# First attention of a four-part Trainium2 kernel: a quarter of the double row maxima computed in the first half, and the maximum rows passed through DRAM

## The chip, the cores and the metric

One core of a Trainium2 chip runs the whole program. The metric is the device time of one execution in microseconds (us), the median over a few executions. The profile describes one execution, taken by the hardware profiler.

## The reference, cut to what matters

Four stages run on 4096 tokens of width 256 (4 sequences of 1024): a first attention and, on the same normalised input, a gating network with experts; then a second attention and a ternary network. Only the first two matter here.

```python
q = _split(lora_linear(x, Wq, bq, Bq, Aq))    # (4, 16 heads, 1024, 16)
k = _split(lora_linear(x, Wk, bk, Bk, Ak))
v = _split(lora_linear(x, Wv, bv, Bv, Av))
scores = jnp.einsum('bhqd,bhkd->bhqk', q, k) * SCALE
attn = jax.nn.softmax(scores, axis=-1)
out = jnp.einsum('bhqk,bhkd->bhqd', attn, v)
```

The softmax is taken with the exact maximum of each query's row subtracted, so the kernel computes all scores twice: once to find the maxima, and once, transposed and with the negated maximum added, for the exponential.

## The kernel before

**The first half** (`first_half`, plan in `first_half_plan`) walks over 8 chunks of 512 tokens. In each chunk 32 experts are run. Expert e takes an "up" step (`mm3`, lines 107 to 109: three matmuls of 128x512 into one PSUM bank), a relu and a square on ScalarE (L490, L496), and a "down" step (L596: eight matmul instructions of 128x128), whose four quarters VectorE scales and adds to an accumulator (L797). Between the experts stand the small steps of the next chunk: turning the tokens, gate and latent, queries and keys ("qk", which go to the DRAM tensor `qk_parts`), values, the shared expert, and VectorE's routing steps ("groups", "chosen", "eight", "weigh", at experts 9, 12, 15 and 18). At experts 1, 3 and 5 come the tail steps of the chunk before. The plan is one list; each engine walks through it in order and runs its own part of each step. `Psum.take` hands each step a bank: the small steps go round banks 0 to 2, "up" round 3 to 5, "down" round 6 and 7. A step waits until the bank's previous user has been read out.

**A double maximum** ("max", n) is one of 512. Unit u = n // 32 is one sequence and one group of four heads. `max_matmuls` (L167) runs two matmuls of 48 rows, each 512 columns wide, into a pair of banks: 128 queries of two heads against 512 keys. The 48 rows are 16 dimensions in three parts of the split precision. `take_max` (L176) reduces the 128x1024 pair to two columns on VectorE. After 16 of them `join_max` (L186) combines the halves, "rows" turns the 16 columns into 16 rows on TensorE (L193), `split_rows` (L203, L205) writes them as a high and a low part, and `store_rows` (L215) issues four small DMAs on the queue of SyncE (SP) that put them as rows 48 and 49 of each half into the query tile `qs`. Against them the key tile `ks` has two rows of ones, so a score matmul of 50 rows gives the score less its maximum.

**The first attention** (`first_attention`, plan in `first_attention_plan`) has 16 units of 16 steps i; each i has two slots j. In a slot stand, in this order on TensorE: what `ahead` hands out (a maximum, now and then "rows"), two score matmuls (L1043), and eight matmuls (L1056, "pv") that apply the weights of the slot before. ScalarE takes two exponentials of 128x512 (L1007). The scores go round three banks (4 to 6), two banks a slot, and a score step asks for both its banks before it issues either matmul. The maxima take turns on two pairs, banks 0 to 3, together with "rows", "one", "two" and "three" (L1066, L1072, L1078), the output side of the attention; bank 7 gathers the output. At the end of eight steps stand 16 pv matmuls in one slot, and ScalarE copies the bank out (L1019). `ahead(slot)` hands out 1 maximum a slot once the start is over; the maxima run up to some 24 slots ahead of the scores that need them.

Before, 13 maxima stand in chunk 8 of the first half (every second expert from 7 on) and 6 around the last steps of the half; `BEGUN` is 19. The other 493 stand in the first attention. Queries and keys of a unit are loaded once, into one of three pairs of tiles, by 18 DMAs (`load_unit`, L140 and L142: six of 128 KB, twelve of 64 KB). Units 0 and 1 are loaded in chunk 8 ("ahead"), the later ones two units ahead. All of these DMAs are on SP's queue, which works through its part of the plan in order too and stops at every wait.

Of the kernel before, what the change touches and what calls it, by code (L numbers as in the profile page):

```python
# [7 lines left out]
F32 = mybir.dt.float32  # L8
# [116 lines left out]
BEGUN = 19  # L125
# [34 lines left out]
def max_matmuls(e, w, P, s, M, qs, ks):  # L160
    n = s[1]
    u, half, j, t, h = n // 32, n // 16 % 2, n // 8 % 2, n // 2 % 4, n % 2
    w.wait_ge(M["q_in"][u % 3][half], 96 * (u // 3 + 1))
    w.wait_ge(M["k_in"][u % 3], 96 * (u // 3 + 1))
# [14 lines left out]
def join_max(e, w, P, s, M):  # L179
    n = s[1]  # L180
    w.wait_ge(*P.emptied(("max", 16 * n + 15)))
    if n >= 4:

        w.wait_ge(*P.filled(("rows", n - 3)))
# [11 lines left out]
def split_rows(e, w, P, s, M):  # L196
# [3 lines left out]
    if n >= 2:  # L200
        u = (n - 2) // 2
        w.wait_ge(M["rows_in"][u % 3][n % 2], 64 * (u // 3 + 1))
# [5 lines left out]
def store_rows(e, w, P, s, M, qs):  # L208
    n = s[1]
    i, h = n // 2 % 3, n % 2  # L210
    w.wait_ge(*P.emptied(s))
    for a in range(2):
        for r in range(2):
            dst = qs[i][64 * a + KS + r:64 * a + KS + r + 1, h, :, :]
            e.dma_start(dst.rearrange("a p (t q) -> a (p t) q", q=128).bitcast(F32),  # L215
                        M["n2"][n % 2][8 * a:8 * a + 8, r, :].bitcast(F32)).then_inc(M["rows_in"][i][h], 16)


def first_half_plan():
# [15 lines left out]
    begin = range(7, E, 2)  # L235
    tail = {1: [("tail_turn",)], 3: [("mix", 0)], 5: [("mix", 1)]}
    for c in range(NCH):
# [3 lines left out]
        for e in range(E):  # L241
# [10 lines left out]
            if c == NCH - 1 and e in begin:  # L252
                p.append(("max", begin.index(e)))
# [3 lines left out]
    def maximum(n):  # L257
        x = len(begin) + n
        return [("max", x), ("both", 0)] if x == 15 else [("max", x)]
# [4 lines left out]
    p += [("mix", last, 0), ("mix_up", last, 1, 0)] + maximum(3)  # L264
    p += [("rows", 0)] + maximum(4)
    p += [("mix_up", last, 1, 1)] + maximum(5)
# [3 lines left out]
def first_half(nc, block, A, M, X):  # L270
    with ExitStack() as ctx:
# [41 lines left out]
        small = n_max = 0  # L313
        in_chunk = sum(s[0] == "max" for s in plan[:plan.index(("down", NCH - 1, E - 1))])
        for s in plan:
            if s[0] == "max":
                x = 6 * (n_max % 2) if s[1] >= in_chunk else 0
                P.take(s, x, x + 1)
                n_max += 1
            elif s[0] == "rows":  # L320
                P.take(s, 4)
# [6 lines left out]
            elif s[0] in ("w_lora", "turn", "gate", "gate_turn", "latent", "qk", "values", "shared", "tail_turn", "mix"):  # L328
                P.take(s, small % 3)
# [25 lines left out]
        def sync(e):  # L355
            w = Waits(e)
            for s in plan:
# [40 lines left out]
                elif k == "ahead":  # L398
# [11 lines left out]
                    load_ones(e, M["one"], M["ks"][c], M["ones_in"])  # L410
                    if c == 1:
                        w.wait_ge(*P.filled(("turn", NCH - 1, 1)))
                        for i in range(4):
                            load_values(e, X, 0, i, M["v0"][i], M["v0_in"])
                elif k == "rows":
                    store_rows(e, w, P, s, M, M["qs"])
# [104 lines left out]
        def tensor(e):  # L521
# [19 lines left out]
            for s in plan:  # L541
# [81 lines left out]
                elif k == "max":  # L623
                    max_matmuls(e, w, P, s, M, M["qs"], M["ks"])
# [205 lines left out]
def first_attention_plan():  # L830
# [4 lines left out]
    p = [("load_v", 0)]  # L835
    late, emitted = [], BEGUN

    def ahead(slot):
        nonlocal emitted
# [3 lines left out]
        n = min(slot + 24, BEGUN + 1 + slot * 10 // 8, 32 * units)  # L843
        while emitted < n:
            out.append(("max", emitted))
            emitted += 1
            if emitted % 16 == 0:
                out.append(("both", emitted // 16 - 1))
                late.append((slot + (2 if slot < 16 else 3), ("rows", emitted // 16 - 1)))
# [4 lines left out]
    for i in range(16 * units):  # L854
        u, h, c = i // 16, i // 8 % 2, i % 8
        if (h, c) == (0, 1) and u + 2 < units:
            p.append(("load", u + 2))
# [26 lines left out]
def first_attention(nc, block, A, M, X):  # L884
    with ExitStack() as ctx:
# [39 lines left out]
        xb = [sb(f"xb{i}", [128, 256]) for i in range(3)]  # L925
# [5 lines left out]
        xb_in = [sem(f"xb_in{i}") for i in range(3)]  # L931
        raw_in, gate_set, size_ready, thr_ready, rounded = (
            sem("raw_in"), sem("gate_set"), sem("size"), sem("thr"), sem("rounded"))
        ones_in = [M["ones_in"], M["ones_in"], sem("ones_in2")]
        pv_done, rc_ready, s2_ready, x1_ready = sem("pv"), sem("rc"), sem("s2"), sem("x1")

        def sync(e):
# [3 lines left out]
            load_ones(e, M["one"], ks[2], ones_in[2])  # L941
            for s in plan:
                k, n = s[0], s[-1]
                if k == "load":
                    i = n % 3
                    if n >= 3:
                        w.wait_ge(*P.filled(("score", 16 * (n - 3) + 15, 1, 1)))
                    load_unit(e, X, n, qs[i], ks[i], q_in[i], k_in[i])
                elif s[:2] == ("weights", "load"):
# [9 lines left out]
                elif k == "rows":  # L959
                    store_rows(e, w, P, s, M, qs)  # L960
                elif k == "one":
                    w.wait_ge(x1_ready, n - 2)
                    e.dma_start(xb[n % 3][:, :], A["x"][n * 128:(n + 1) * 128, :]).then_inc(xb_in[n % 3], 16)

        def pool(e):
# [7 lines left out]
            for s in plan:  # L973
# [13 lines left out]
                if k == "three":  # L987
# [4 lines left out]
                    w.wait_ge(xb_in[n % 3], 16 * (n // 3 + 1))  # L992
                    e.tensor_tensor(gx, s2[n % 2][:, :], xb[n % 3][:, :], ALU.add).then_inc(x1_ready, 1)
# [28 lines left out]
        def tensor(e):  # L1022
            w = Waits(e)
            for s in plan:
# [4 lines left out]
                if k == "max":  # L1029
                    max_matmuls(e, w, P, s, M, qs, ks)  # L1030
                elif k == "rows":
                    turn_rows(e, w, P, s, M)
                elif k == "score":
                    i, j = s[1], s[2]
                    u, h, c = i // 16, i // 8 % 2, i % 8
                    w.wait_ge(ones_in[u % 3], 32 if u % 3 == 2 else 64)
                    w.wait_ge(rows_in[u % 3][h], 64 * (u // 3 + 1))
                    w.wait_ge(k_in[u % 3], 96 * (u // 3 + 1))
# [1147 lines left out]
```

## Time and profile before

| | |
|---|---|
| median of 3 executions | 3143.11 us (3139.87 to 3151.77) |
| profiled execution, first to last instruction | 3149.4 us |
| its own device time | not listed apart from the three executions; the span is 2.4 us under the longest of them |
| first half | up to about 678 us |
| first attention | about 678 to 1451 us |
| remaining stages | to the end |
| busy over the span | PE 96%, DVE 67%, ACT 59%, POOL 32% |

A busy PE is one that has a matmul in flight; matmuls overlap, so a share near 100% doesn't mean that no more fits in. The granted clock of TensorE is at its full 2.4 GHz almost throughout. The lines of the trace below give start times in us from the first instruction. PEld is the load of weights, which runs beside the matmuls. Where a wait is given, the name behind the arrow is what ended it.

### The profile page before, as it was taken

How to read it: one execution, taken by the hardware profiler on the slowest of the kernel's cores; microseconds unless marked ns; L12 is line 12 of the kernel's file. 1: busy time of each engine (PE TensorE's matmuls, PEld its weight loads, DVE VectorE, ACT ScalarE, POOL GpSimd, SP SyncE). 2: the span in 40 equal slices, each digit the busy share in tenths (PEclk: the TensorE clock that was granted, in tenths of full speed). 3: DMA queues.
4: the chain of work that ended last, by engine and by line, in shares of the span. 5: the costliest groups of instructions: out<-in, count | busy, mean ns of one | idle time of the engine just before them, and what ended most of it. 6: DMA issues, size and time to landing. Idle time of an engine off the chain costs nothing. (4 is left out here: it accounts for less than half of the span.)

```text
span 3149.4 us, 66407 instructions
## 1 busy us (share of the span) xinstructions
PE 3012.4 (96%) x23638; PEld 2264.0 (72%) x23638; DVE 2118.6 (67%) x5888; ACT 1863.2 (59%) x4638; POOL 1017.1 (32%) x1627
## 2 busy tenths in 40 slices
PE   7999999999999999997988999999999999999998
PEld 5888888853444444434877888788887888788886
DVE  5666666678989989975655555655556555555556
ACT  4666666647877778773445555455554555455553
POOL 0000000001100000001016666576656666566663
PEclk9999999989999999998999999999999999999999
DMA  4111111232333232103224444344443444244432
GB/s 150 50 48 48 48 48 41 60 68 44 69 50 64 35 75 45 30 9 116 83 69 110 99 101 94 103 122 101 94 107 93 114 103 95 67 114 105 102 87 68
DMA packets 296707, 246.35 MB, mean 78 GB/s; under 512 B 149180, under 2 KB 231740, under 8 KB 296252
## 3 DMA queue, kind: packets, MB, share of 16 engines
q1 hardware_dynamic: 296380, 242.11, 31.7%
q8 instruction: 191, 3.13, 0.4%
q14 instruction: 136, 1.11, 0.1%
HBM read 100.71 MB, written 44.04 MB: 46 GB/s over the span
## 5 line engine op out<-in xcount | busy, mean ns | idle before, releaser
L1838 ACT ACTIVATE b_pp<-b_pp,b_nm 128x192 f32<-128x192 f32 (+2 forms) x1024 | 472.8, 463 | 447.6 <-DVE b_nm L2005 366.1
L1007 ACT ACTIVATE a_pt<-ps 128x512 f32<-128x512 f32 x1024 | 556.1, 595 | 178.9 <-PE ps L1043 177.9
L176 DVE TENSOR_REDUCE mx<-ps 128x2 f32<-128x1024 f32 x512 | 622.3, 1224 | 58.6 <-PE ps L167 44.0
L1808 POOL TENSOR_SCALAR b_pp<-b_pp,b_rc 128x192 f32<-128x192 f32 x960 | 389.2, 428 | 383.9 <-DVE b_rc L2014 383.9
L2026 DVE COPY b_pt<-ps 128x384 f32<-128x384 f32 (+2 forms) x336 | 182.1, 556 | 316.7 <-PE ps L1927 301.4
L2005 DVE CUSTOM_DVE_ANT_0 b_pp<-ps,b_mk 128x192 f32<-128x192 f32 x960 | 276.3, 354 | 136.8 <-PE ps L1906 136.8
L797 DVE SCALAR_TENSOR_TENSOR f_yac<-ps,f_cw,f_yac 128x128 f32<-128x128 f32 x992 | 278.1, 344 | 125.3 <-PE ps L596 123.0
L596 PEld LDWEIGHTS ps<-w,f_sq 128*128 128x128 f32 x2048 | 265.2, 191 | 26.5 <-issue 6.0
L596 PE MATMUL ps<-w,f_sq 128*128 128x128 f32 x2048 | 270.2, 275 | 0.3
L1961 PE MATMUL ps<-b_wo,b_oT 128*128 128x256 f32 x1024 | 241.6, 380 | 3.7 <-ACT b_vv L1831 3.7
L1056 PE MATMUL ps<-a_pt,a_v 128*32 128x256 f32 x3072 | 242.0, 395 | 0.0
L1927 PE MATMUL ps<-ident,b_pp 128*128 128x128 f32 x1440 | 234.2, 273 | 2.7 <-DVE b_qp L1983 2.5
L990 POOL TENSOR_TENSOR a_s<-a_s,g 128x256 f32<-128x256 f32 x32 | 23.4, 731 | 573.5 <-DVE a_s L1114 573.5
L1906 PE MATMUL ps<-b_kp,b_qp 64*128 64x192 f32 x1920 | 189.9, 337 | 19.5 <-ACT b_vv L1831 11.6
L1961 PEld LDWEIGHTS ps<-b_wo,b_oT 128*128 128x128 f32 x1024 | 185.3, 190 | 25.3 <-ACT b_vv L1831 4.4
L1927 PEld LDWEIGHTS ps<-ident,b_pp 128*128 128x128 f32 x1440 | 177.7, 141 | 34.3 <-issue 3.7
L490 ACT ACTIVATE rl<-ps 128x512 f32<-128x512 f32 x256 | 151.8, 593 | 79.8 <-PE ps L109 75.4
L1906 PEld LDWEIGHTS ps<-b_kp,b_qp 64*128 64x128 f32 x1920 | 154.9, 188 | 58.1 <-issue 58.1
L1831 ACT ACTIVATE b_vv<-ps 128x256 f32<-128x256 f32 x256 | 97.6, 381 | 166.0 <-PE ps L109 165.8
L1980 DVE TENSOR_TENSOR b_qf<-ps,xt 128x512 f32<-128x512 f32 x256 | 174.5, 682 | 29.7 <-PE ps L109 29.7
L1838 ACT ACTIVATION_READ_ACCUMULATOR b_pp<-b_pp,b_nm 128x1 f32 x1024 | 191.2, 187 | 0.0
L1953 PE MATMUL ps<-b_pt,b_vv 128*64 128x128 f32 x960 | 189.3, 279 | 0.0
(282 smaller groups left out, 7332.8 us busy)
## 6 DMA issues: line engine op xcount, KB each, us to landing
b_rt<-b_qf SPq DMA_DIRECT2D x1024, 64.0 KB, 2.0
qk_parts<-f_aa SPq DMA_DIRECT2D x32, 512.0 KB, 2.7
v_rows<-f_va_ SPq DMA_DIRECT2D x16, 512.0 KB, 2.8
rl<-in_W1qT SPq DMA_DIRECT2D x64, 128.0 KB, 2.6
rl<-in_W1kT SPq DMA_DIRECT2D x64, 128.0 KB, 2.7
rl<-in_W1vT SPq DMA_DIRECT2D x32, 256.0 KB, 3.2
b_wo<-in_W1oT SPq DMA_DIRECT2D x16, 512.0 KB, 4.2
b_vs<-b_vv SPq DMA_DIRECT2D x60, 128.0 KB, 2.9
```

The costliest lines, as they stand in the source:

```text
L176: e.tensor_reduce(M["mx"][kh % 3][:, :, jt, h], P.pair(s), AX.X, ALU.max, negate=True).then_inc(P.free_sem(s), 1)
L596: m = e.matmul(P.ap(s)[:, i * 128:(i + 1) * 128], sq[d % 4][:, i * 128:(i + 1) * 128], M["w2"][:, s[2], :], start=True, stop=True)
L797: m = e.scalar_tensor_tensor(out=o, in0=src, scalar=by, in1=o, op0=ALU.mult, op1=ALU.add)
L1007: e.activation(pt[(4 * i + 2 * j + a) % 12][:, :], P.ap((*s, a)), ACT.Exp).then_inc(P.free_sem((*s, a)), 1)
L1056: m = e.matmul(P.ap(group)[32 * j:32 * j + 32, x], vs[b % 2][c][:, 4 * g + j, :], pt[(4 * i + j) % 12][:, x], start=c == half == 0, stop=c ...
L1808: m = e.tensor_scalar(x, x, r[:, 2 * u + h:2 * u + h + 1], 1.0, ALU.mult, ALU.mult)
L1838: e.activation(x, x, ACT.Exp, bias=nm[n % 4][:, c:c + 1], scale=-1.0, accum_out=sm[n % 4][:, c:c + 1]).then_inc(exp_done, 1)
L1906: m = e.matmul(scores(u, h), q[r, d:d + 128], kk[r, d:d + 192], start=True, stop=True)
L1927: m = e.transpose(P.ap(f)[:, c * 128:(c + 1) * 128], pp[n % 3][:, at:at + 128], ident[:, :])
L1953: e.matmul(o1, v[:, i + u, right + 64:right + 128], y[:, 2, :], start=u == 0, stop=False)
L1961: m = e.matmul(P.ap(s)[:, 0:256], oT[:, n % 2 * 4 + c, t * 128:(t + 1) * 128], wo[n % 2][:, c, :], start=c == 0, stop=c == 3)
L2005: m = e.tensor_tensor_reduce(out=weights(n, u, h), in0=scores(u, h), in1=mask, scale=-0.125, scalar=3e38, op0=ALU.add, op1=ALU.min, accum_ ...
```

## The change

- 128 of the 512 maxima now come before the first attention: 122 in chunks 2 to 8, 6 at the end of the half as before. `maxima_of_chunks` places them from expert 8 of chunk 2 on, at two out of three experts; a unit's load is issued 8 experts before its first maximum. In chunk 8 the last stands at expert 18, and 13 of them fall in this chunk. Six "rows" steps stand in the chunks and one in chunk 8 (rows 0 to 6); row 7 comes in slot 2 of the attention.
- From the first of these loads on, "max" has banks 0 and 1, the small steps and "rows" banks 2 and 5, and "up" banks 3 and 4.
- The maxima read tiles of their own (`qm`, `km`; a second pair from unit 5 on, in `w1b`), and the scores read `qs` and `ks`, of which there are two pairs in place of three. So each unit is loaded twice: once for its maxima and once for its scores.
- Maximum rows go to a DRAM tensor `nm` by one DMA of 16 KB, and from there into `qs` by two DMAs of 8 KB, after a wait for the first.
- In the attention no maximum stands in the first slots; from slot 6 on there are 4 in 5 slots.
- `xb` has two buffers in place of three. The scratch space of the software DMA is set to 1024.

```diff
-BEGUN = 19
+BEGUN = 128
+AT_END = 6
+def max_buffer(u):
+    return int(u > 4 and u % 2 == 1)
+def max_loads(u):
+    return sum(max_buffer(v) == max_buffer(u) for v in range(u + 1))
...
+def load_max(e, X, M, u):
+    i = max_buffer(u)
+    load_unit(e, X, u, M["qm"][i], M["km"][i], M["qm_in"][i], M["km_in"][i])
+def max_matmuls(e, w, P, s, M):
...
-        m = e.matmul(P.pair(s)[:, a, :], qs[u % 3][r, half, j, t * 128:(t + 1) * 128],
-                     ks[u % 3][r, j, h * CH:(h + 1) * CH], start=True, stop=True)
+        m = e.matmul(P.pair(s)[:, a, :], M["qm"][i][r, half, j, t * 128:(t + 1) * 128],
+                     M["km"][i][r, j, h * CH:(h + 1) * CH], start=True, stop=True)
...
 def split_rows(e, w, P, s, M):
...
-        w.wait_ge(M["rows_in"][u % 3][n % 2], 64 * (u // 3 + 1))
+        w.wait_ge(M["rows_out"][n % 2], 16 * (n // 2))
...
+def store_rows(e, w, P, s, X, M):
     w.wait_ge(*P.emptied(s))
+    e.dma_start(X["nm"][n].rearrange("r p t -> p r t"), M["n2"][n % 2][:, :, :].bitcast(F32)).then_inc(M["rows_out"][n % 2], 16)
+def load_rows(e, w, X, M, n):
+    u, h = n // 2, n % 2
+    w.wait_ge(M["rows_out"][h], 16 * (u + 1))
     for a in range(2):
+        dst = M["qs"][u % 2][64 * a + KS:64 * a + KX, h, :, :].rearrange("r j t -> r (j t)")
+        e.dma_start(dst.bitcast(F32), X["nm"][n, :, 8 * a:8 * a + 8, :].rearrange(
+            "r p t -> r (p t)")).then_inc(M["rows_in"][u % 2][h], 16)
+def maxima_of_chunks():
+    at, x = {}, E
+    for u in range(BEGUN // 32):
+        at.setdefault(x, []).append(("load_max", u))
+        x += 8
+        for k in range(32):
+            n = 32 * u + k
+            if n >= BEGUN - AT_END:
+                break
+            y = x + k * 3 // 2
+            at.setdefault(y, []).append(("max", n))
+            if k % 16 == 15:
+                at[y].append(("both", n // 16))
+                at.setdefault(y + 3, []).append(("rows", n // 16))
+        x = y + 1
...
             if e + 2 < E:
                 p.append(("up", c, e + 2))
-            if c == NCH - 1 and e in begin:
-                p.append(("max", begin.index(e)))
+            p += begun_at.get((c, e), [])
             p.append(("down", c, e))
...
+    p += [("mix_up", last, 1, 1)] + maximum(5) + [("load_max", BEGUN // 32)]
...
+            elif s[0] in ("w_lora", "turn", "gate", "gate_turn", "latent", "qk", "values", "shared", "tail_turn", "mix", "rows"):
+                P.take(s, (2, 5)[small % 2] if beside else small % 3)
                 small += 1
             elif s[0] == "up":
-                P.take(s, 3 + (s[1] * E + s[2]) % 3)
+                P.take(s, 3 + (s[1] * E + s[2]) % (2 if beside else 3))
...
+                    for h in range(2):
+                        load_rows(e, w, X, M, 2 * c + h)
...
+                elif k == "load_max":
+                    if c:
+                        w.wait_ge(*P.filled(("max", 32 * c - 1)))
+                    else:
+                        for i in range(2):
+                            w.wait_ge(aa_out[i], 16 * 4)
+                    load_max(e, X, M, c)
...
-    p = [("load_v", 0)]
-    late, emitted = [], BEGUN
+    p = [("load_v", 0), ("load_max", BEGUN // 32 + 1)]
+    late, emitted, loaded, turned = [(2, ("rows", BEGUN // 16 - 1))], BEGUN, 2, BEGUN // 16 - 1
...
-        n = min(slot + 24, BEGUN + 1 + slot * 10 // 8, 32 * units)
+        n = min(BEGUN + max(0, slot - 6) * 4 // 5, 32 * units)
...
+            if emitted % 32 == 0 and emitted // 32 + 1 < units:
+                out.append(("load_max", emitted // 32 + 1))
...
+        if (h, c) == (0, 1) and 1 <= u < units - 1:
+            p.append(("load", u + 1))
+            loaded = u + 2
+            p += [("load_rows", n) for n in range(2 * u + 2, min(turned, 2 * u + 4))]
...
                 if k == "load":
-                    i = n % 3
-                    if n >= 3:
-                        w.wait_ge(*P.filled(("score", 16 * (n - 3) + 15, 1, 1)))
+                    i = n % 2
+                    w.wait_ge(*P.filled(("score", 16 * (n - 2) + 15, 1, 1)))
...
                 elif k == "one":
-                    w.wait_ge(x1_ready, n - 2)
+                    w.wait_ge(x1_ready, n - 1)
```

## Rows read from the trace of the kernel before

**Rows 1.** The page: span, busy time of each engine, and the group of maxima (busy us, mean ns).

```profile
span 3149.4 us, 66407 instructions
...
PE 3012.4 (96%) x23638; PEld 2264.0 (72%) x23638; DVE 2118.6 (67%) x5888; ACT 1863.2 (59%) x4638; POOL 1017.1 (32%) x1627
...
L176 DVE TENSOR_REDUCE mx<-ps 128x2 f32<-128x1024 f32 x512 | 622.3, 1224 | 58.6 <-PE ps L167 44.0
```

**Rows 2.** Busy time by stage: PE, PEld, DVE, ACT, POOL, PEclk, DMA share, GB/s.

```profile
309.60:334.10 24.50, 24.50 (x159) 21.90 (x157) 21.90 (x109) 16.29 (x26) 0.00 (x0) 1.00 0.17 66
617.46:657.32 39.86, 39.86 (x253) 31.78 (x252) 35.55 (x94) 25.48 (x42) 0.00 (x0) 1.00 0.39 68
678.00:703.50 25.50, 22.73 (x120) 8.02 (x120) 15.32 (x13) 14.06 (x25) 0.31 (x3) 0.53 0.54 105
704.00:1403.00 699.00, 665.27 (x5994) 291.30 (x5990) 633.49 (x665) 536.71 (x986) 57.89 (x58) 0.99 0.26 47
```

**Rows 3.** Timeline, first half (start us, us, engine, line; [idle before <-releaser]).

```profile
562.04 0.48 PE L107 MATMUL ps<-f_xlh,w1b_h 128*128 128x512 f32 x1
...
563.64 0.48 PE L107 MATMUL ps<-f_xlh,w1b_h 128*128 128x512 f32 x1
...
620.85 0.49 PE L167 MATMUL ps<-xl,xh 48*128 48x512 f32 x2
...
643.74 0.50 PE L167 MATMUL ps<-xl,xh 48*128 48x512 f32 x2
...
644.17 1.16 PE L596 MATMUL ps<-w,f_sq 128*128 128x128 f32 x8
...
659.01 0.50 PE L167 MATMUL ps<-xl,xh 48*128 48x512 f32 x2
```

**Rows 4.** Timeline, first attention, slots with a maximum each.

```profile
1376.09 0.50 PE L167 MATMUL ps<-xl,xh 48*128 48x512 f32 x2
...
1376.42 0.42 PE L1043 MATMUL ps<-w1b_h,w1b_l 50*128 50x512 f32 x2
...
1376.77 0.64 PE L1056 MATMUL ps<-a_pt,a_v 128*32 128x256 f32 x8
...
1377.34 0.51 PE L167 MATMUL ps<-xl,xh 48*128 48x512 f32 x2
...
1380.58 0.64 PE L1056 MATMUL ps<-a_pt,a_v 128*32 128x256 f32 x8
```

**Rows 5.** Timeline, first attention, the last slots, which hold no maximum.

```profile
1405.73 0.64 PE L1056 MATMUL ps<-a_pt,a_v 128*32 128x256 f32 x8
...
1406.61 0.51 PE L1043 MATMUL ps<-xh,xl 50*128 50x512 f32 x2 [0.24 <-ACT a_pt L1007]
...
1407.11 1.08 ACT L1007 ACTIVATE a_pt<-ps 128x512 f32<-128x512 f32 x2 [0.16 <-PE ps L1043]
...
1414.70 1.07 PE L1056 MATMUL ps<-a_pt,a_v 128*32 128x256 f32 x16
```

**Rows 6.** Waits: PEld in the first attention, then the SP queue from 600 us.

```profile
PEld ps L167 <- DVE mx L176: 37.4, 93, 1.0
...
SPq L215 <- DVE n L205: 504.3, 32, 33.9
```

**Rows 7.** Timeline, a slot with a transposition (L1072): with a maximum, then without.

```profile
932.71 0.64 PE L1056 MATMUL ps<-a_pt,a_v 128*32 128x256 f32 x8
...
934.59 0.64 PE L1056 MATMUL ps<-a_pt,a_v 128*32 128x256 f32 x8
...
1421.60 0.64 PE L1056 MATMUL ps<-a_pt,a_v 128*32 128x256 f32 x8
...
1422.97 0.64 PE L1056 MATMUL ps<-a_pt,a_v 128*32 128x256 f32 x8
```

**Rows 8.** Timeline at the start of the first attention: PE idle, and twelve DMA issues.

```profile
680.62 0.79 PE L1043 MATMUL ps<-xh,xl 50*128 50x512 f32 x2 [2.11 <-ACT a_pt L1007]
...
683.85 5.56 SPq L142 DMA_DIRECT2D w1b_h<-qk_parts  x12
```

More of the change, by code:

```diff
@@ L181, in join_max @@
     w.wait_ge(*P.emptied(("max", 16 * n + 15)))
-    if n >= 4:
+    if ("rows", n - 3) in P.at:
         w.wait_ge(*P.filled(("rows", n - 3)))
@@ L233, in first_half_plan @@
             26: [("shared", 2)], 28: [("values", 1)], 30: [("shared", 3)]}
-    begin = range(7, E, 2)
+    begun_at = maxima_of_chunks()
     tail = {1: [("tail_turn",)], 3: [("mix", 0)], 5: [("mix", 1)]}
@@ L257, in maximum @@
     def maximum(n):
-        x = len(begin) + n
-        return [("max", x), ("both", 0)] if x == 15 else [("max", x)]
+        x = BEGUN - AT_END + n
+        return [("max", x), ("both", x // 16)] if x % 16 == 15 else [("max", x)]
     p += [("mix_up", last, 0, 0)] + maximum(0)
@@ L263, in first_half_plan @@
     p += [("mix_up", last, 0, 1), ("mix_end", last, 0)] + maximum(2)
-    p += [("mix", last, 0), ("mix_up", last, 1, 0)] + maximum(3)
-    p += [("rows", 0)] + maximum(4)
-    p += [("mix_up", last, 1, 1)] + maximum(5)
+    p += [("mix", last, 0), ("mix_up", last, 1, 0)] + maximum(3) + maximum(4)
+    p += [("mix_up", last, 1, 1)] + maximum(5) + [("load_max", BEGUN // 32)]
     return p + [("mix_end", last, 1), ("mix", last, 1)]
@@ L312, in first_half @@
         P = M["banks"].stage()
-        small = n_max = 0
-        in_chunk = sum(s[0] == "max" for s in plan[:plan.index(("down", NCH - 1, E - 1))])
+        small, beside = 0, False
         for s in plan:
+            if s == ("load_max", 0):
+                beside = True
             if s[0] == "max":
-                x = 6 * (n_max % 2) if s[1] >= in_chunk else 0
+                x = 6 * (s[1] % 2) if s[1] >= BEGUN - AT_END else 0
                 P.take(s, x, x + 1)
-                n_max += 1
-            elif s[0] == "rows":
-                P.take(s, 4)
             elif s[0] == "mix_up":
@@ L842, in ahead @@
             out.append(late.pop(0)[1])
-        n = min(slot + 24, BEGUN + 1 + slot * 10 // 8, 32 * units)
+            turned += 1
+            if turned <= 2 * loaded:
+                out.append(("load_rows", turned - 1))
+        n = min(BEGUN + max(0, slot - 6) * 4 // 5, 32 * units)
         while emitted < n:
@@ L848, in ahead @@
                 out.append(("both", emitted // 16 - 1))
-                late.append((slot + (2 if slot < 16 else 3), ("rows", emitted // 16 - 1)))
+                late.append((slot + 3, ("rows", emitted // 16 - 1)))
+            if emitted % 32 == 0 and emitted // 32 + 1 < units:
+                out.append(("load_max", emitted // 32 + 1))
         return out
@@ L924, in first_attention @@
         s2 = [sb(f"s2{i}", [128, 256]) for i in range(2)]
-        xb = [sb(f"xb{i}", [128, 256]) for i in range(3)]
+        xb = [sb(f"xb{i}", [128, 256]) for i in range(2)]
         raw, ones = sb("raw", [128, 2, FF]), sb("ones", [128, 128])
@@ L930, in first_attention @@
         v_in = [[M["v0_in"], sem("v0_in")], [sem(f"v1_in{i}") for i in range(2)]]
-        xb_in = [sem(f"xb_in{i}") for i in range(3)]
+        xb_in = [sem(f"xb_in{i}") for i in range(2)]
         raw_in, gate_set, size_ready, thr_ready, rounded = (
             sem("raw_in"), sem("gate_set"), sem("size"), sem("thr"), sem("rounded"))
-        ones_in = [M["ones_in"], M["ones_in"], sem("ones_in2")]
         pv_done, rc_ready, s2_ready, x1_ready = sem("pv"), sem("rc"), sem("s2"), sem("x1")
@@ L940, in sync @@
                 w.wait_ge(*done)
-            load_ones(e, M["one"], ks[2], ones_in[2])
             for s in plan:
@@ L2066, in build @@
             "xl": sb("xl", [128, 2, L], FR),
[L2067 to L2069 removed]
+            "q_in": [[ctx.enter_context(nc.semaphore(f"q_in{i}{h}")) for h in range(2)] for i in range(2)],
+            "k_in": [ctx.enter_context(nc.semaphore(f"k_in{i}")) for i in range(2)],
+            "qm_in": [[ctx.enter_context(nc.semaphore(f"qm_in{i}{h}")) for h in range(2)] for i in range(2)],
+            "km_in": [ctx.enter_context(nc.semaphore(f"km_in{i}")) for i in range(2)],
+            "rows_in": [[ctx.enter_context(nc.semaphore(f"rows_in{i}{h}")) for h in range(2)] for i in range(2)],
+            "rows_out": [ctx.enter_context(nc.semaphore(f"rows_out{h}")) for h in range(2)],
             "rl": [sb(f"rl{i}", [128, CH]) for i in range(2)],
```

67 lines of the change are left out of this document (33 added, 34 removed).

## The prediction

> **What bounds the kernel now.** I read the page first, then the busy times by stage, then the timelines of one expert step and of one slot, and last the waits. The page [rows 1] names PE as the busiest engine, with VectorE far behind over the whole span. By stage [rows 2] it looks different: in the first attention (704 to 1403 us) VectorE is busy 633.5 of 699 us, 91%, PE 665.3. The maxima are the reason: a reduce takes 1224 ns [rows 1], and a slot holds one. The reader is to see in this row that two engines are nearly full and to ask which of them would let a slot end sooner.
>
> The timelines answer that. In a slot with a maximum [rows 4] PE starts the maximum at 1376.09, the scores 0.33 us later, the pv matmuls 0.35 us after these, and the next maximum 0.57 us on: 1.25 us of PE with no gap, beside 1.22 us of VectorE. Three such slots take 1380.58 - 1376.77 = 3.81 us, 1.27 us each. In the last slots of the stage no maximum is left [rows 5]: seven of them take 1414.70 - 1405.73 = 8.97 us, **1.28 us each**. So a slot from which the maximum is gone is not shorter. What holds it there is a ring of ScalarE and PE: the scores wait for ScalarE (the idle 0.24 us in the row), ScalarE starts 0.50 us after the scores, its two exponentials take 1.08 us, and since a score step wants both of its banks out of three, it can be issued only when the first of the two exponentials (0.54 us) of the slot before is done. 0.50 + 0.54 + 0.24 = 1.28. VectorE's busy time in that stretch has no part in it.
>
> VectorE costs time only where PE waits for it. That is in slots that hold something beside the maximum: in a slot with a transposition [rows 7] 934.59 - 932.71 = 1.88 us with a maximum, and 1422.97 - 1421.60 = 1.37 us without. PE's weight loads waited for the maxima's reduce 37.4 us in 93 cases in the whole stage [rows 6].
>
> In the first half PE is full: 39.86 of 39.86 us and 24.50 of 24.50 us in two stretches [rows 2]. An expert step without small steps lasts 563.64 - 562.04 = 1.60 us [rows 3], and VectorE has room on the average. Whatever is put on PE there lengthens the half.
>
> **Part 1: 109 maxima go into chunks 2 to 7.** Of the 122 in the chunks, 13 stand in chunk 8, where 13 stood before, and the six at the end stay. The price of one is in the rows of chunk 8: from the maximum at 620.85 to the one at 659.01 are ten pairs of expert steps with one maximum a pair, 38.16 us, 3.82 a pair; less two steps of 1.60 this is **0.62 us** a maximum [rows 3]. It is not VectorE's doing, since from 617.46 to 657.32 VectorE is busy 35.55 of 39.86 us and PE all of it [rows 2]. 109 x 0.62 = 67.6 us. In the attention a maximum takes 0.33 us of PE up to the scores [rows 4]; here 0.43 us pass from its start to that of the down step (643.74 to 644.17) [rows 3], and the rest is lost before and behind it. The two prices, 0.33 and 0.62, are the ends for this term; I take 0.62, because it was measured at the very place.
> The Trainium skill has a rule that speaks against the move (TensorEngine Tiling (Array Packing), Key Properties): a change of the tiling mode drains TensorE. A maximum of 48 rows stands beside scores of 50 in the attention, and between full 128-row matmuls in the chunks. By the price in the attention's row the term would be 109 x 0.33 = 36 us; by a rule of two more changes of mode for each it is the larger one, and the rows of chunk 8 agree with it.
>
> **Part 2: what VectorE can't take in the chunks.** Experts 9 to 19 of a chunk carry the routing; there VectorE is busy 21.9 of 24.5 us [rows 2]. Eleven steps get some 7 maxima: VectorE 21.9 + 7 x 1.22 = 30.4, PE 24.5 + 7 x 0.62 = 28.8. VectorE is over by 1.6 us in each of six chunks, and with a single pair of banks for the maxima PE can't run ahead of it. 6 x 1.6 = 10 us; ends 0 (gaps before a unit's load fall into such a stretch, and lags are made up) and 30 us (three times as much, if each of some four coupled waits in a stretch costs 1.2 us). Two "up" banks in place of three: three "up" steps stand in a row at a chunk's start and the third now waits for the first relu; some 0.3 us x 6 = 2 us, between 0 and 5. Elsewhere a bank's reader has an expert step of 1.60 us more than it needs, so nothing. Seven row turns in place of one, with 0.3 us of PE each: 2 us. **First half: + 82 us.**
>
> **Part 3: DMAs.** A unit is loaded twice: 16 x 18 more issues, twelve of which take 5.56 us [rows 8], 0.46 each, so 133 us more of SP's time. SP waits 504.3 us for the rows from 600 us on [rows 6], so that is covered. A load takes 8.3 us of issuing and some microseconds to land; eight expert steps give at least 8 x 1.60 = 12.8 us and mostly more, because small steps stand between: 0, at worst 3 us for each of four units. While SP issues for 8 us, the stores of queries and keys behind it are late; their buffers have a slack of six expert steps. Four small row DMAs become one store, a wait and two loads; a row is turned at the latest some 7 slots (9 us) before it is read, so the round trip is hidden, except perhaps for the last rows: 0 to 3 us. At the start of the attention SP issues the load of unit 4, then four loads of values, then that of unit 5; the first maximum (slot 6) and the fifth chunk of values (slot 8) may wait 0 to 3 us. `xb` with two buffers: SP waits at "one" for the output step before the last, up to a few us, with nothing urgent behind it; 0 to 1 us at the end. All together + 2.
>
> **Part 4: the first attention.** PE loses 109 maxima, 36 us of its own work at 0.33, and its waits for VectorE, 37.4 us. The two can't both be had: plain slots stay at 1.27 to 1.28 us by the ring, so the 36 us count only where a slot was longer than the ring, and there four fifths of the slots keep their maximum. VectorE's load a slot falls to 0.8 x 1.22 = 0.98 us, which leaves room for its other work in 1.27 us, so nearly all waits for it go. I take 37 us, and 3 us for the start, where the clock is low (0.53 from 678 to 703.5 us [rows 2], after PE had stood idle 2.11 us in front of the second scores [rows 8]) and six slots lose their maximum. That idle time is ScalarE's first exponential and stays. **Attention: - 40 us**; ends 15 (a wait of PE for VectorE turns into a wait for ScalarE in most cases) and 76 (37 + 36 + 3, PE's own time is what counts).
>
> **The sum.** 67.6 + 10 + 2 + 2 + 2 - 40 = + 44 us. The profiled execution has a span of 3149.4 and would have 3193; against the median of 3143.1, 6 us below it, that is **3187 us**, slower by 1.4%. No other stage is touched.
>
> **The rivals.**
> *PE's own time sets the slot* (the other side). If ScalarE's ring gave way as soon as VectorE was relieved, 76 us would go in the attention; and if a maximum in the chunks cost what it does there, 0.33, the half would gain only 36 + 6. The time would be 3143 - 34 = 3109. The one mechanism is that slots run at PE's 0.35 + 0.57 us plus 0.33 x 0.8 = 1.18 us in place of 1.28. It decides from a ring of under 1.19 us on. For it: ScalarE alone needs only 1.08 us a slot, VectorE is 91% busy. Against it: the seven slots of [rows 5], which had neither VectorE nor a maximum and took 1.28. With the ring at 1.18 and the price at 0.62 it is 3143 + 84 - 76 = 3151, no change that can be told.
> The Trainium skill would have it so (Perfetto Trace Analysis, Identifying the Most-Contended Engine): occupancy is the measure for VectorE, and the engine with the highest is to be relieved first. By that rule relieving VectorE shortens the stage; the trace agrees on the occupancy but not that the slot follows it.
> *VectorE becomes the bound of the chunks.* Two thirds of 1.22 us are added to each expert step; if its waits for PE (0.4 us a step) can't be used because both wait for one pair of banks, PE stalls at most maxima: 0.4 x 109 = 44 us more than forecast, 3231. For it: one pair of banks and the routing steps. Against it: in chunk 8, with a maximum at every second step, PE waits for nothing.
> *The change doesn't do what it says*: loads of units come late, PE stalls at the first maximum after each, and its clock falls to 1.2 GHz behind it as at 680 us. Five stalls of some 4 us each: 3207, hard to tell from the forecast but by the profile.
>
> **How the numbers follow.** Two executions of this kernel differ so much that 0.5% (16 us) is about what can be told from no change. Forecast 0.70; VectorE bound in the chunks 0.10; late loads 0.06; PE's own time with the dear price 0.10; with the cheap one 0.04. The last is faster, the one before it the same; the forecast's own range, from 68 + 0 + 4 - 60 to 68 + 30 + 8 - 20, reaches a little into "same" too, and some of the one at 3151 lies above the limit. Slower 0.86, same 0.10, faster 0.04. The range 3155 to 3222 holds the forecast with its bounds and the late loads, and leaves out the two rivals at the ends.
>
> **What the profile would show.** Chunks 2 to 7 longer by 13 to 15 us each, PE still full, the first attention starting some 80 us later. In the attention some 40 us less, VectorE at 75 to 80% busy, its waits as the releaser of PE gone, ScalarE's waits for the scores unchanged, slots without a maximum at 1.28. It would be wrong if slots of 1.18 us stood there, or if the chunks grew by under 8 us, or if PE in the chunks waited for VectorE at most maxima.

## The result and the profile after

The changed kernel takes 3199.07 us (median of 4, 3191.17 to 3202.90) against 3142.61 us of the kernel before (4 runs). The ratio is 1.0165, interval 1.0132 to 1.0199: **slower by 1.65%**. Forecast were 3187 us and a range of 3155 to 3222. The profiled execution has a span of 3201.1 us and a device time of 3202.9, so 1.8 us lie around the span; that points to the one of 3151.77 us as the profiled execution of before (span 3149.4), and the two profiles differ by 51.7 us.

The page of the changed kernel, first the span and the engines, then the group of the maxima:

```profile
span 3201.1 us, 66690 instructions
...
PE 3058.6 (96%) x23638; PEld 2258.6 (71%) x23638; DVE 2104.0 (66%) x5888; ACT 1863.9 (58%) x4638; POOL 1013.8 (32%) x1627
...
L194 DVE TENSOR_REDUCE mx<-ps 128x2 f32<-128x1024 f32 x512 | 623.3, 1223 | 175.0 <-PE ps L185 166.3
```

The same 512 reduces of 1223 ns stand there as in [rows 1]. PE is busy 46 us longer for the same 23638 matmuls, and its idle time hardly differs (142.5 us, before 137.0). What moved is seen when the two profiles are cut at the same events (starts of first down steps of chunks, starts of the first and the last exponential; us):

```
stretch                                     before    after   difference
up to chunk 2's first down step              124.1    125.2       +1.1
chunks 2 to 7 (109 maxima more)              472.5    544.7      +72.2
chunk 8 up to the first exponential           83.3     81.5       -1.8
first to last exponential                    755.4    738.9      -16.5
from there to the end                       1714.0   1710.7       -3.3
```

(The parts before and after differ by a few us from one execution to the next in the unchanged stages too.) So the price in the first half was 72 us and the return in the attention 16. By stage, columns as in [rows 2] (chunks 2 to 7, the start of the attention, the rest of it):

```profile
125.20:665.00 539.80, 537.53 (x3153) 428.91 (x3154) 429.37 (x1382) 299.23 (x495) 6.04 (x6) 1.00 0.18 51
...
753.40:791.00 37.60, 36.77 (x207) 11.85 (x207) 12.81 (x12) 21.61 (x40) 0.00 (x0) 0.51 0.56 93
791.00:1474.00 683.00, 641.34 (x5812) 274.54 (x5812) 505.63 (x544) 539.19 (x993) 57.83 (x58) 1.00 0.43 74
```

In the chunks PE is busy 537.5 of 539.8 us, as full as it was. In the attention VectorE is busy 505.6 of 683.0 us, 74%, where it was 91% [rows 2]. A fifth of its load in the stage is gone, and the stage has shrunk by 2%.

One chunk's expert steps with a maximum each, to be held against [rows 3]:

```profile
333.02 0.51 PE L107 MATMUL ps<-f_xlh,w_h 128*128 128x512 f32 x1
...
333.92 0.50 PE L185 MATMUL ps<-km,qm 48*128 48x512 f32 x2
334.34 1.16 PE L642 MATMUL ps<-w,f_sq 128*128 128x128 f32 x8
335.26 0.48 PE L107 MATMUL ps<-f_xlh,w_h 128*128 128x512 f32 x1
...
337.48 0.48 PE L107 MATMUL ps<-xh,wqkv_h 128*128 128x512 f32 x1
```

Two steps with a maximum take 2.24 and 2.22 us, from one "up" to the next, against 1.60 without. The 0.42 us between the maximum (L185) and the down step (L642) are about those of [rows 3] (0.43). In all the six chunks grew by 11.2 us with 16 or 17 maxima and 13.3 to 14.0 us with 21: 72.2 / 109 = 0.66 us each. Who waited there, from the weight loads of chunks 2 to 7:

```profile
PEld ps L185 <- DVE mx L194: 6.6, 12, 1.2
PEld ps L107 <- ACT rl L536: 2.3, 6, 0.4
```

The maxima's weight loads waited 6.6 us for VectorE in all, and those of "up" 2.3 us for a relu that had yet to empty one of the two banks; in the kernel before neither wait stands in these chunks. How the routing steps went (prediction, part 2) is seen in chunk 4, where the eleven steps of experts 9 to 19 hold seven maxima:

```profile
336.60:365.80 29.20, 28.94 (x174) 22.65 (x172) 28.65 (x114) 16.26 (x27) 0.00 (x0) 1.00 0.14 55
```

They last 29.2 us, PE is busy for 28.9 and VectorE for 28.7 of them.

In the attention, two plain slots of the changed kernel, first with a maximum in each, then without (from pv to pv, 1.25 and 1.28 us, as in [rows 4, 5]):

```profile
1106.15 0.64 PE L1114 MATMUL ps<-a_pt,a_v 128*32 128x256 f32 x8
...
1107.40 0.64 PE L1114 MATMUL ps<-a_pt,a_v 128*32 128x256 f32 x8
```

```profile
1475.45 0.64 PE L1114 MATMUL ps<-a_pt,a_v 128*32 128x256 f32 x8
1476.30 0.50 PE L1101 MATMUL ps<-w_h,w_l 50*128 50x512 f32 x2 [0.20 <-ACT a_pt L1064]
1476.73 0.64 PE L1114 MATMUL ps<-a_pt,a_v 128*32 128x256 f32 x8
```

And the waits over the stage; the second row answers to the 37.4 us of [rows 6]:

```profile
PE ps L1101 <- ACT a_pt L1064: 36.4, 116, 0.9
...
PEld ps L185 <- DVE mx L194: 15.7, 45, 0.5
```

The waits of PE's weight loads for VectorE have shrunk to 15.7 us, but PE now stands before scores for 36.4 us, waiting for ScalarE; this was 24.1 us in the kernel before, 2.1 of them at the start of the stage, which the window of the changed kernel (from 755 us) leaves out. One wait has taken a part of the other's place.

### The profile page after: what moved, and what is told of

Same layout as the page of the kernel before. It is cut to its first block and busy times, and to the rows that moved or that the text cites. A ratio compares the mean times of both kernels' runs of the same rounds, so it can differ in the third digit from the quotient of the medians.

```text
span 3201.1 us, 66690 instructions
## 1 busy us (share of the span) xinstructions
PE 3058.6 (96%) x23638; PEld 2258.6 (71%) x23638; DVE 2104.0 (66%) x5888; ACT 1863.9 (58%) x4638; POOL 1013.8 (32%) x1627
## 5 line engine op out<-in xcount | busy, mean ns | idle before, releaser
L194 DVE TENSOR_REDUCE mx<-ps 128x2 f32<-128x1024 f32 x512 | 623.3, 1223 | 175.0 <-PE ps L185 166.3
L642 PEld LDWEIGHTS ps<-w,f_sq 128*128 128x128 f32 x2048 | 257.2, 191 | 42.6 <-issue 30.0
L642 PE MATMUL ps<-w,f_sq 128*128 128x128 f32 x2048 | 282.0, 281 | 0.5 <-DVE f_yac L843 0.3
L2010 PE MATMUL ps<-b_pt,b_vs 128*64 128x128 f32 x960 | 190.0, 280 | 0.0
```

The source lines that it names most:

```text
L194: e.tensor_reduce(M["mx"][kh % 3][:, :, jt, h], P.pair(s), AX.X, ALU.max, negate=True).then_inc(P.free_sem(s), 1)
L642: m = e.matmul(P.ap(s)[:, i * 128:(i + 1) * 128], sq[d % 4][:, i * 128:(i + 1) * 128], M["w2"][:, s[2], :], start=True, stop=True)
L2010: e.matmul(o0, vs[x][:, i + u, :], y[:, 0, :], start=u == 0, stop=False)
```

## Experiments

Slots are compared by what PE holds between the starts of two score steps. "Low" are slots in which the first score matmul took over 0.5 us (0.4 to 0.5 at the full clock); all other rows are slots at the full clock. Count and mean in us, for "low" count and sum; e3 and e10 are below:

```
slot holds                      before       after        e3           e10
pv, maximum                     309 1.277    250 1.297    317 1.278    294 1.297
pv alone                         13 1.276     82 1.223     13 1.275     35 1.244
pv, maximum, rows                29 1.893     17 1.836     29 1.474      -
pv, rows                          -            -            -           16 1.248
pv, maximum, "two"               24 1.926     20 1.801     24 1.628      -
pv, "two"                         -            6 1.314      -           25 1.310
pv, maximum, "one"               24 1.872     20 1.861     24 1.851     22 1.856
pv, maximum, "three"             24 2.313     18 2.348     24 2.316      -
pv, "three"                       -            7 2.005      -           24 1.999
low clock                        17 (36.9)    22 (44.5)     8 (16.6)    23 (43.6)
```

**e1 and e2: the ring of scores and exponentials loosened.** In both kernels:

```diff
                     for a in range(2):
                         w.wait_ge(*P.before((*s, a)))
-                    for a in range(2):
                         r = slice(64 * a, 64 * a + KX)
                         e.matmul(P.ap((*s, a)), ...
```

> The kernel before, in which a score step waits for the bank of its first tile, issues that matmul, and only then waits for the bank of the second (before: it waits for both first). Theory, the ring of ScalarE and the scores sets a slot: the first score can be issued 0.54 us earlier relative to the exponentials, slots without a maximum fall from 1.28 us towards ScalarE's 1.1, slots with one stay at PE's 1.25; the stage loses 5 to 15 us, 3130 to 3138 in all. Rival, VectorE bounds the stage: no change (within 3 us).

> The same edit in the changed kernel. Theory: a fifth of the slots has no maximum and falls from 1.23 to 1.28 us to about 1.12, and the slots with one from 1.30 to 1.25; some 25 us less, 3174. Rival, something else (PE's own time, the low clock) sets the slots: no change, 3199.

e1 took 3148.75 us against 3145.33 (ratio 1.0015, 0.9999 to 1.0031): no change. But the attention was 739.9 us long, 15.5 less, and the last slots show how. From pv to pv, eight slots without a maximum:

```profile
1391.07 0.64 PE L1055 MATMUL ps<-a_pt,a_v 128*32 128x256 f32 x8
...
1400.30 1.07 PE L1055 MATMUL ps<-a_pt,a_v 128*32 128x256 f32 x16
```

9.23 us, 1.15 a slot, against 1.28 in [rows 5]: the ring did hold these slots. Plain slots with a maximum did not get shorter (1.315 us between scores, 1.277 before). The larger part of the gain lies in the pairs of slots at the end of eight steps, where PE may now run ahead. In the same profile the second attention, of which no line was changed, was 1517.6 us long, from its first matmul to the end of the program; in the kernel before it was 1506.8. It was 1519.0 in e2 too, and 1504 to 1509 in the ten other profiles. PE waited there for ScalarE's copies of values 19.2 us in e1 and 11.6 before. Why a wait taken out of the first attention should do that in the second, with the gate network between them, was not found, and it stays open. e2 took 3191.02 us (ratio to the kernel before 1.0152, 1.0115 to 1.0188). That is 8 us under the changed kernel and not the 25 forecast, and as the two intervals overlap it can't be told from no change. In its profile the attention lost 20.5 us, though more slots ran at the low clock (35 in place of 22), and the second attention took 15 of them back. Its plain slots without a maximum fell to 1.015 us, those with one rose to 1.355 where 1.25 were expected.

**e3 and e4: what VectorE and the maxima cost in the attention of before.** e3 shortens only the reduce, e4 the matmuls as well (written out here with the value 64, which the kernels pass as an argument in the first attention alone):

```diff
-    e.tensor_reduce(..., P.pair(s), AX.X, ALU.max, negate=True)
+    e.tensor_reduce(..., P.pair(s)[:, :, 0:64], AX.X, ALU.max, negate=True)
...
-        m = e.matmul(P.pair(s)[:, a, :], ..., ks[u % 3][r, j, h * CH:(h + 1) * CH], ...)
+        m = e.matmul(P.pair(s)[:, a, 0:64], ..., ks[u % 3][r, j, h * CH:h * CH + 64], ...)
```

> The kernel before; in the first attention each maximum's reduce takes only the first 64 of 512 keys of each half (so 448 of 512 are left out of the maximum), its matmuls stay whole. VectorE loses about 1.0 us in each of 493 slots. Theory: only PE's waits for VectorE go, and PE and the ring keep a slot at 1.25 to 1.28 us; the stage goes from 756 to 715 to 735 us. Rival, VectorE bounds the stage: it falls by over 80 us, to the next bound.

> The kernel before; in the first attention both the matmuls and the reduce of each maximum cover only 64 of 512 keys of each half, so the maxima cost next to nothing on either engine, while all waits stay. Theory: the ring holds a slot at 1.25 to 1.28 us even so, and the stage ends near 700 us. Rival, PE or VectorE sets the slot: PE is left with 0.92 us a slot and ScalarE with 1.09, so the stage falls to 600 to 620 us.

e3 took 3118.88 us in its one run (e3 to e7 have one run each). VectorE's load in the stage fell from 91% to 29%, PE's went from 95% to 97%:

```profile
704.00:1380.00 676.00, 657.61 (x6014) 291.07 (x6018) 197.80 (x665) 540.38 (x993) 57.92 (x58) 1.00 0.27 49
```

The attention shrank from 755.4 to 727.2 us. This is the test of the theory in its purest form: a plain slot took 1.278 us without VectorE's load and 1.277 with it. Only slots with rows (0.42 x 29 = 12 us) and "two" (0.30 x 24 = 7 us) got shorter; "one" and "three" didn't. Taking away two thirds of VectorE's work is worth 20 us here, and the remaining 8 us came from nine slots fewer at the low clock.

e4 was to show the ring alone. In slots at the full clock it did: 252 plain slots of 1.280 us with next to no maximum in them. Two of them, from pv to pv:

```profile
1212.67 0.64 PE L1056 MATMUL ps<-a_pt,a_v 128*32 128x256 f32 x8
...
1213.94 0.64 PE L1056 MATMUL ps<-a_pt,a_v 128*32 128x256 f32 x8
...
1215.24 0.64 PE L1056 MATMUL ps<-a_pt,a_v 128*32 128x256 f32 x8
```

But the stage didn't shrink to 700 us: it grew to 777.8, and the kernel took 3168.97 us. The windows (PEclk is the seventh column, after the busy times) show why:

```profile
680.20:746.60 66.40, 63.96 (x398) 24.29 (x400) 11.59 (x42) 36.76 (x68) 0.00 (x0) 0.50 0.27 62
746.60:850.00 103.40, 99.36 (x675) 37.84 (x675) 18.90 (x69) 65.52 (x120) 11.38 (x6) 0.60 0.25 52
850.00:1400.00 550.00, 531.12 (x4812) 240.17 (x4810) 158.90 (x546) 423.40 (x782) 46.38 (x53) 0.94 0.28 47
```

For 66 us PE was busy 96% of the time and its clock was granted at 0.50, that is 1.2 GHz; after that it rose and fell back several times, until 1030 us. 97 slots ran low, 205.8 us in place of some 130. In this execution the stage was slower with less work on PE, and the low clock accounts for it: at its full-clock mean of 1.384 us all 511 slots would take 707 us, an estimate, near the 700 expected. Neither theory had this. It is one execution; the eleven other profiles have 8 to 35 low slots. What PE did in front of the falls stands in the last section.

**e5 to e7: what a maximum costs in a chunk.** All three change the first half of the changed kernel alone. e5 shortens the reduce as in e3 and e6 reduce and matmuls as in e4. e7:

```diff
-    for a in range(2):
+    for a in range(2 * times):
+        a = a % 2
```

with times = 2 in the first half.

> The changed kernel; in the first half each maximum's reduce takes only 64 of 512 keys of each half (448 of 512 are left out of the maximum), the matmuls stay whole. Changed kernel: chunks of 90.0 us with 16 or 17 maxima and 92 to 93 us with 21, against 78.75 without any, 0.66 us a maximum. Theory, PE bounds the chunks and pays 0.62 us a maximum: chunks of 89.3 and 91.8 us. Rival, VectorE has become the bound: chunks under 85 us.

> The changed kernel; in the first half both the matmuls and the reduce of each maximum cover only 64 of 512 keys of each half. If the change of shape between full and 48-row matmuls is what costs, most of the 0.62 us stays: 0.35 to 0.45 us a maximum, chunks of 85 to 86.5 us. If the 512 columns are the cost, under 0.15 us stay: chunks under 81.5 us.

> The changed kernel; in the first half each maximum's two matmuls are issued twice in a row into the same banks (same result). If a fixed part comes with each maximum, the second pair costs only its columns, 0.2 to 0.3 us: chunks of 94 and 97 to 98 us. If the price is proportional, 0.6 us: chunks of 101 and 106 us.

Chunks from first down step to first down step, in us: those with 16 or 17 maxima, and those with 21. A maximum's price is taken against 78.75 with none, from the chunks with 17 and from those with 21:

```
                         16 or 17      21             a maximum
changed kernel           89.9-90.0     92.1, 92.7     0.66, 0.64-0.66
e5, small reduce         89.5-89.9     91.8, 91.8     0.64, 0.62
e6, tiny maxima          86.2-86.3     87.5, 87.5     0.44, 0.42
e7, matmuls twice        93.5-93.6     96.6, 96.6     0.87, 0.85
```

The same two steps as above, "up" to "up", first e6, then e7:

```profile
323.82 0.51 PE L107 MATMUL ps<-f_xlh,w_h 128*128 128x512 f32 x1
...
325.86 0.48 PE L107 MATMUL ps<-f_xlh,w_h 128*128 128x512 f32 x1
...
327.87 0.48 PE L107 MATMUL ps<-xh,wqkv_h 128*128 128x512 f32 x1
```

```profile
340.98 0.51 PE L107 MATMUL ps<-f_xlh,w_h 128*128 128x512 f32 x1
...
343.46 0.48 PE L107 MATMUL ps<-f_xlh,w_h 128*128 128x512 f32 x1
...
345.91 0.47 PE L107 MATMUL ps<-xh,wqkv_h 128*128 128x512 f32 x1
```

2.04 and 2.01 us in e6, 2.48 and 2.45 in e7, against 2.24 and 2.22. So all that VectorE held up is 0.02 us a maximum (six chunks of e5 are 2.4 us shorter than those of the changed kernel). Seven eighths of the columns of the pair are worth 0.21 us, and a second pair of full width behind the first costs 0.21 us. What is left, **about 0.4 us, comes with a maximum whatever its width**: 0.40 by e6 (0.43 less 0.03 for the 64 columns that it keeps), 0.43 by e7 (0.64 less 0.21). It is paid where matmuls of 48 rows stand between matmuls of 128. The Trainium skill says that a change of the tiling mode drains TensorE (TensorEngine Tiling (Array Packing), Key Properties); e6 and e7 agree, in that the fixed part is paid once for two pairs in a row. That it is the change of mode and not the shape of the first matmul as such was not tried by itself.

**e8: the order at the start of the attention**, in the kernel before:

```diff
-        n = min(slot + 24, BEGUN + 1 + slot * 10 // 8, 32 * units)
+        n = min(slot + 24, BEGUN + 4 + slot * 10 // 8, 32 * units)
...
-    p += ahead(0) + [("score", 0, j) for j in range(2)]
+    p += [("score", 0, 0)] + ahead(0) + [("score", 0, 1)]
```

> The kernel before; at the start of the first attention the four maxima due there stand between the first and the second score step (before: one ahead of both, and PE idle for 2.1 us in front of the second). If that idle time is what brings the clock to 1.2 GHz until 703 us, the low stretch goes and 8 to 12 us with it: 3134. If not, the stretch stays and the time changes by under 3 us.

3144.66 us against 3145.70 (ratio 0.9997, 0.9982 to 1.0012): no change in the time. In the profile the attention was 749.3 us long, 6 less, with 11 slots at the low clock in place of 17; the clock still fell, for 14 us at 679 us where it was 24 before. So filling a part of the idle time did not do away with the low stretch. Whether it shortened it is not shown: with the order of before the stretch was 17 us long in e3 and 21 in e1, and kernels with the very same attention differ by more (see e9).

**e9: fewer maxima ahead.**

```diff
-BEGUN = 128
+BEGUN = 96
-    return int(u > 4 and u % 2 == 1)
+    return int(u > 3 and u % 2 == 0)
-        n = min(BEGUN + max(0, slot - 6) * 4 // 5, 32 * units)
+        n = min(BEGUN + max(0, slot - 6) * 7 // 8, 32 * units)
```

> The changed kernel with 96 in place of 128 maxima ahead of the attention: 77 in chunks 2 to 7 in place of 109, 13 in chunk 8; in the attention 7 in 8 slots hold one in place of 4 in 5. Theory, each maximum in a chunk costs 0.66 us there and gives back only some 0.15 us in the attention: 32 fewer are 21 us less in the half and 4 to 6 us more in the attention, 3183. Rival, the loss comes from what the change brings along (two pairs of score tiles, double loads, rows through DRAM) and not with the number: 3195 to 3203.

One thing in this text is not as the plan turned out: the 13 maxima of chunk 8 went first, so 90 stood in chunks 2 to 6 and none in chunks 7 and 8. The number moved is 32 all the same. 3179.61 us (ratio 1.0110, 1.0088 to 1.0131), 19.5 less than the changed kernel. The half became 21.9 us shorter up to the first exponential (chunk 7 took 78.8 us, the length without maxima). The attention was 733.5 us long, 5.4 us shorter where 4 to 6 longer were expected: only 12 slots ran low, 21.5 us in place of 44.5. That is not to be laid to the 96: e5, e6 and e7 run the changed kernel's attention line for line, and had 21, 12 and 22 low slots, e6 with an attention of 731.0 us in place of 738.9. At the full clock e9 did lose, if less than expected: 713.8 us for 499 slots, 1.430 a slot, against 696.2 for 489, 1.424, which over the stage is 3 us. The loss goes with the number of maxima in the chunks, as forecast, and not with the double loads or the rows through DRAM, which are all in this kernel too.

**e10: no maximum beside rows, "two" and "three"**, in the changed kernel:

```diff
-    def ahead(slot):
+    def ahead(slot, beside=False):
...
+        if slot < 470:
+            n = min(n, emitted + 1)
+            if beside or any(x[0] == "rows" for x in out):
+                n = emitted
         while emitted < n:
...
-        p += ahead(2 * i + 2)
+        p += ahead(2 * i + 2, p[-1][0] in ("two", "three"))
```

> The changed kernel; in the first attention a maximum due in a slot that holds a rows step, a second transposition or the output product is put off to the next free slot, one a slot. Theory: a plain slot takes a maximum for 0.07 us (1.22 without, 1.30 with), a slot with rows, transposition or product loses 0.58, 0.49 and 0.34 us when its maximum goes; some 60 maxima move, the attention loses 20 to 25 us, 3176. Rival, the slots are set by PE's sum of work wherever the maxima stand: no change.

3176.32 us (ratio 1.0096, 1.0073 to 1.0120): 22.8 us less than the changed kernel, and the attention 718.3 us long, 20.6 less, with 23 low slots in place of 22, so the clock has no part in it. A slot with "two" and no maximum, pv to pv:

```profile
1006.39 0.64 PE L1118 MATMUL ps<-a_pt,a_v 128*32 128x256 f32 x8
1006.96 0.44 PE L1134 MATMUL ps<-ident,a_av 128*128 128x128 f32 x2
...
1007.76 0.64 PE L1118 MATMUL ps<-a_pt,a_v 128*32 128x256 f32 x8
```

1.37 us, where 1.88 stood with a maximum [rows 7]. The maxima that were put off went into plain slots at almost nothing (1.297 with one, 1.244 without). The change had left 127 slots of the attention without a maximum where 23 were before, and four in five of these 104 were plain slots, which hardly get shorter. Even so the kernel stays 34 us above the one before.

## Why the prediction was right

It named the sign, the mechanism and the size within 12 us of the median (3187 against 3199); between the profiles 44 us were forecast and 51.7 came. The upper end of its range, 3222, is lower than its own sum gives: 68 + 30 + 8 - 20 is 86, which is 3229; and the 20 and 60 taken there for the attention are not the ends 15 and 76 of part 4. By its steps:

- **The price of a maximum in a chunk** was forecast at 0.62 us from chunk 8. In the trace it is 0.66, of which e5 gives 0.02 to VectorE. Right, and the ground given (PE full, and a loss before and behind the 48-row matmuls) is borne out by e6 and e7.
- **VectorE in the routing steps**: 10 us forecast, with ends of 0 and 30. Measured are 6.6 us of waits of PE's weight loads in chunks 2 to 7, and 2.4 us of time by e5. Too high. With seven maxima VectorE had 30.4 us of work due in the eleven steps; it did 28.7 in their 29.2 us and the rest in the steps behind, and e5 takes 0.3 us off the stretch where 1.6 were forecast. Two "up" banks: 2 us forecast, 2.3 in the waits of weight loads. These terms overlap in the 0.66 us a maximum; chunks 2 to 7 grew by 72 us in all, where the first half was forecast to grow by 82. Four of the six grew by 11.2 us and two by 13.3 and 14.0, where the text named 13 to 15 for each.
- **DMAs**: forecast at 2 us. PE never waited for a load of maxima, for rows or for values; the longest idle stretch at the start is again the first exponential's (PE's timeline of the changed kernel):

```profile
752.21 0.49 PE L1101 MATMUL ps<-xh,xl 50*128 50x512 f32 x2 [3.03 <-ACT a_pt L1064]
```

  That is 3.03 us in place of 2.11 [rows 8]. Before its first exponential ScalarE loads a table, 1.28 us in both kernels. The load started 0.57 us after the first scores in the kernel before and 1.49 us in the changed one, behind an idle time of 0.79 us that the timeline puts down to VectorE's last step of the first half (L853):

```profile
750.17 1.28 ACT L1064 ACT_TABLE_LOAD   x1 [0.79 <-DVE g L853]
```

- **The attention** is the step that failed in size: 40 us less forecast, 16.5 less measured, near the end of 15 that the text kept for it. The mechanism was right: plain slots stayed at the ring's 1.28 us (e3: 1.277 and 1.278). Wrong was the term "nearly all waits for it go. I take 37 us". First, the 37.4 us were waits of weight loads, and these run ahead of the matmuls; in e3 no such wait for a maximum's reduce is left, and that is worth 20 us. Second, at four maxima in five slots the slots with rows and "two" mostly keep theirs (1.836 and 1.801 us), 15.7 us of the waits stayed where none were to, and PE's waits for ScalarE grew from 24.1 to 36.4 us. Third, "3 us for the start" did not come: 22 slots ran at the low clock in place of 17. Their number is not shown to be the change's doing, since e6 had 12 in the same attention. At the full clock alone the mean slot went from 1.456 to 1.424 us, 17 us over the stage, so the missing 24 us are not the clock's.
- The rival in which PE's own time sets the slot (1.18 us) is refuted: 82 slots without a maximum took 1.223 us and those with one 1.297, where the mean was 1.277 before, so that it stayed (1.279 over both). e1 shows what it would have needed. The rule of the Trainium skill named beside it (Perfetto Trace Analysis, Identifying the Most-Contended Engine) is to optimize the engine of the highest occupancy first. It would have bought little here: VectorE fell from 91% to 29% in e3, and 28 us of 755 went.
- VectorE as the bound of the chunks is refuted by e5, late loads by the absence of any such wait.

The two errors partly cancelled: the first half came out 10 us shorter than forecast, the attention 24 us longer. That the sum was only 8 us off in the profiles is luck to that extent; the sign does not hang on it.

## What to carry to other kernels

An engine at 91% beside one that is full doesn't set the time by being busy: look for slots in which its work is absent, and see whether they are shorter. Here seven of the last slots of the stage said in advance that they weren't. When work is to be moved, price it at the place where it goes, between the neighbours it will have there (here 0.33 us of PE in front of scores of nearly the same shape, 0.66 between full matmuls), and take away from the old place those pieces that stand beside other work, since only these slots are longer than the ring; e10 got more out of the same move than the move itself had.

## What the runs showed of the hardware that was not expected

- TensorE's granted clock stayed at 0.50 (1.2 GHz) while the engine was busy 96% of the time, for 66 us on end in e4. At the start of the attention it was low for 38 us in the changed kernel and for 24 in the kernel before, and fell in or just behind an idle stretch of 2 to 3 us in front of the second score step; in e4 it fell at 677.9 us, just before that stretch. In the kernel before it was low again from 772 to 785 us, with PE busy all the time, and in e4 six times more. In front of each of these later falls, by 1 to 3 us, PE was idle for 0.85 us in the kernel before and for 0.74 or 0.75 in e4. Between 690 and 1400 us PE was idle for 0.7 to 0.9 us 3 times in the kernel before, 8 times in the changed one and 29 times in e4, where the maxima fill next to nothing. So falls and idle times of this length go together in e4, but only six of the 29 brought a fall. Slots at the low clock were 17 before, 22 after, 97 in e4, 8 in e3, 12 in e9, and 21, 12 and 22 in e5, e6 and e7, whose attention is the changed kernel's. What decides their number was not found.
- Within one kernel the run time follows the mean granted clock: three runs of the kernel before had 3136.5 us of span at 0.993, 3140.5 at 0.989 and 3157.5 at 0.983. Beside that a gain of 6 us within one stage (e8) can't be told in the total. The 15.5 us of e1 are another matter: in its profile the second attention took 10.8 of them back.
- A pair of 48-row matmuls among full ones costs about 0.4 us plus 0.21 to 0.24 us for its 512 columns (e6); a second pair behind it costs 0.21 (e7).
- Waits of weight loads overstate what the engine waited for costs: 37.4 us of them for the maxima's reduce went in e3, and some 20 us of time.
